# Window scores of a two-layer decoder contracted over 32 rows of the array instead of 128

## The edit

One plain copy of the keys per stream takes the place of the four masked ones. Queries and keys of a score product are cut to the 32 rows of the head group. The fill of the padding and the semaphore counts follow. The masked queries, the additive window mask product, the number of products and the rounds stay.

```diff
-        KP = [[view(q, 8576, W + S), view(w, 5120, W + S), view(q, 6912, W + S), view(q, 10620, W + S)]
-              for q, w in zip(arena_q, arena_w)]
+        KP = [view(a, 8576, W + S) for a in arena_q]
...
-        a_sp, a_vwc, a_tanh = signals("a_copied", 6, 1, 1)
+        a_sp, a_vwc, a_tanh = signals("a_copied", 3, 1, 1)
...
-        kp_zero = signal("window_zeroed", 4)
+        kp_zero = signal("window_zeroed", 1)
...
                     inv_std(1, s)
-                    for g in range(4):
-                        pool.memset(KP[s][g][:, 0:W], 0.0).then_inc(kp_zero[s].sem, 1)
+                    pool.memset(KP[s][:, 0:W], 0.0).then_inc(kp_zero[s].sem, 1)
...
                     pe.wait_ge(a_qm[s].sem, a_qm[s].at(turn, 1))
-                    pe.wait_ge(a_sp[s].sem, a_sp[s].at(turn, 5))
+                    pe.wait_ge(a_sp[s].sem, a_sp[s].at(turn, 2))
...
-                    pe.wait_ge(a_sp[s].sem, a_sp[s].at(turn, 6))
+                    pe.wait_ge(a_sp[s].sem, a_sp[s].at(turn, 3))
...
-                        pe.wait_ge(kp_zero[s].sem, kp_zero[s].at(turn, 4))
+                        pe.wait_ge(kp_zero[s].sem, kp_zero[s].at(turn, 1))
...
-                        half, g = v // 4, v % 4
+                        half, r = v // 4, slice(32 * (v % 4), 32 * (v % 4) + 32)
                         mm(bank(s, 0), winq[:], winmask[:, half * P:(half + 4) * P], stop=False)
                         for u in range(8):
                             n = 8 * half + u
                             for h in range(4):
-                                m = mm(bank(s, 0)[32 * h:32 * h + 32, u * 64:(u + 1) * 64], Qm[s][:, n, h],
-                                       KP[s][g][:, n * W:(n + 2) * W], start=False)
+                                m = mm(bank(s, 0)[32 * h:32 * h + 32, u * 64:(u + 1) * 64], Qm[s][r, n, h],
+                                       KP[s][r, n * W:(n + 2) * W], start=False)
...
-                    for g in range(4):
-                        act.activation(KP[s][g][:, W:], bank(s, 1), ACT.Identity,
-                                       scale=con["group"][:, g:g + 1]).then_inc(a_sp[s].sem, 1)
+                    copy(KP[s][:, W:], bank(s, 1)).then_inc(a_sp[s].sem, 1)
```

## What the kernel has to compute

```python
def _local_window_attn(Q, K, V):            # W = 32, D = 8
    nb = Sx // W
    Qb = Q.reshape(Bx, H, nb, W, D)
    Kp = jnp.pad(K, ((0, 0), (0, 0), (W, 0), (0, 0))).reshape(Bx, H, nb + 1, W, D)
    Vp = jnp.pad(V, ((0, 0), (0, 0), (W, 0), (0, 0))).reshape(Bx, H, nb + 1, W, D)
    Kw = jnp.concatenate([Kp[:, :, :-1], Kp[:, :, 1:]], axis=3)
    Vw = jnp.concatenate([Vp[:, :, :-1], Vp[:, :, 1:]], axis=3)
    ...
    sc = jnp.einsum('bhnid,bhnjd->bhnij', Qb, Kw) / np.sqrt(D).astype(np.float32)
    sc = jnp.where(mask[None, None], sc, -jnp.inf)
    p = jax.nn.softmax(sc, axis=-1)
    out = jnp.einsum('bhnij,bhnjd->bhnid', p, Vw)
```

## The kernel as it stood

| quantity | value |
|---|---|
| time, median of 3 runs | 1166.74 us (1163.71 to 1173.88) |
| span of the profiled execution | 1172.6 us |
| TensorE (PE) busy | 1035.9 us, 88% |
| weight loads (PEld) busy | 688.9 us, 59% |
| DVE busy | 696.4 us, 59% |
| ScalarE (ACT) busy | 487.6 us, 42% |
| GpSimd (POOL) busy | 78.3 us, 7% |

### One profiled run, no edit

One profiled execution on the slowest core, in us unless ns is written; L12 is line 12 of the kernel. 1 busy time (PEld: TensorE's weight loads), 2 busy tenths in 40 slices (PEclk: granted clock), 3 DMA queues, 4 the chain that ended last, 5 costly groups with the idle time before them and its releaser, 6 DMA issues.

```text
span 1172.6 us, 23348 instructions
## 1 busy us (share of the span) xinstructions
PE 1035.9 (88%) x8935; PEld 688.9 (59%) x8967; DVE 696.4 (59%) x1766; ACT 487.6 (42%) x1354; POOL 78.3 (7%) x167
## 2 busy tenths in 40 slices
PE   4879799999998977888687979999999989678895
PEld 2646456666665655555455454666666737546555
DVE  4787655655554364765669783456556444646655
ACT  3533244544542034764354323344445320366631
POOL 2110100000000000000112120000000001000011
PEclk9978999999999998998989799699999999999977
DMA  7000000000000000000000000000000000000000
GB/s 186 4 2 2 1 1 1 1 2 1 2 1 1 1 1 1 2 1 1 23 23 4 1 1 1 1 2 1 2 1 1 1 1 1 1 0 2 1 1 18
DMA packets 14567, 8.73 MB, mean 7 GB/s; under 512 B 5817, under 2 KB 13782, under 8 KB 14454
## 3 DMA queue, kind: packets, MB, share of 16 engines
q1 hardware_dynamic: 14006, 7.14, 2.3%
q10 hardware_dynamic: 256, 0.05, 0.0%
q0 software_dynamic: 192, 0.01, 0.0%
HBM read 6.15 MB, written 1.05 MB: 6 GB/s over the span
## 4 chain that ended last, share of the span: by engine, by line
PE 71%; DVE 15%; ACT 7%; issue 4%; DMA 1%; POOL 1%; SPq 0%; DVEq 0%; ACTq 0%; POOLq 0%
PE PS L511 58%; PE PS L698 5%; ACT arena_q L1166 4%; PE PS L726 2%; PE PS L724 2%; DVE mx L1553 2%; PE PS L597 2%; DVE bn L1310 1%; PE PS L844 1%; DVE mx L1367 1%; DVE arena_w L1372 1%; DVE x_tm L1320 1%; POOL rstd L444 1%; DVE arena_q L1383 1%; ACT arena_w L1074 1%
## 5 line engine op out<-in xcount | busy, mean ns | idle before, releaser
L511 PE MATMUL PS<-arena_q 128*32 128x64 f32 (+3 forms) x2368 | 326.0, 312 | 16.1 <-ACT arena_q L1012 5.8
L511 PEld LDWEIGHTS PS<-arena_q 128*32 128x32 f32 (+2 forms) x2368 | 166.8, 139 | 129.9 <-issue 108.8
L1012 ACT ACTIVATE arena_w<-PS 128x384 f32<-128x384 f32 (+3 forms) x244 | 113.4, 466 | 202.3 <-PE PS L726 186.3
L1436 DVE TENSOR_REDUCE mx<-PS 128x1 f32<-128x666 f32 x128 | 109.0, 851 | 84.3 <-PE PS L511 82.2
L511 PE MATMUL PS<-arena_w,arena_q 128*64 128x128 f32 (+5 forms) x3328 | 155.7, 271 | 1.2
L511 PEld LDWEIGHTS PS<-arena_w,arena_q 128*64 128x64 f32 (+4 forms) x3328 | 129.9, 124 | 18.6 <-issue 17.7
L1444 DVE COPY arena_w<-PS 128x384 f32<-128x384 f32 x128 | 71.1, 556 | 77.8 <-PE PS L698 77.6
L1166 ACT ACTIVATE arena_q<-PS,nb 128x154 f32<-128x154 f32 x256 | 96.4, 393 | 47.5 <-DVE nb L1555 47.3
L1110 ACT ACTIVATE arena_q<-PS,nb 128x666 f32<-128x666 f32 x128 | 104.5, 817 | 22.9 <-DVE nb L1437 16.6
L1012 ACT ACTIVATE arena_q<-PS 128x512 f32<-128x512 f32 (+6 forms) x72 | 43.2, 622 | 95.7 <-PE PS L511 87.3
L1553 DVE TENSOR_REDUCE mx<-PS 128x4 f32<-128x616 f32 x64 | 51.1, 798 | 46.4 <-PE PS L511 45.4
(11 more groups left out here) (248 smaller groups left out, 1496.7 us busy)
## 6 DMA issues: line engine op xcount, KB each, us to landing
x_tm<-in_x SPq DMA_DIRECT2D x4, 256.0 KB, 5.3
c_w<-in_L_ffn_weights SPq DMA_DIRECT2D x2, 512.0 KB, 6.7
out_x<-result SPq DMA_DIRECT2D x4, 256.0 KB, 2.9
table<-in_table SPq DMA_DIRECT2D x1, 834.0 KB, 4.5
b_wkv<-in_L_xattn_Wkv SPq DMA_DIRECT2D x1, 512.0 KB, 6.9
arena_w<-in_table SPq DMA_DIRECT2D x1, 320.0 KB, 6.7
c_tm<-in_ctx SPq DMA_DIRECT2D x4, 77.0 KB
arena_w<-in_L_ffn_W_fc SPq DMA_DIRECT2D x1, 256.0 KB, 5.0
```

Source lines behind the costliest of these rows:

```text
L511: return pe.matmul(out_, lhsT, rhs, start=start, stop=stop, skip_group_check=True)
L1012: return act.activation(dst, src, ACT.Copy)
L1436: own(s, dve.tensor_reduce(mx[s][:, u:u + 1], PS[s][:, 0:NK], AX, ALU.max))
```

## Timing with the edit

Change in run time: +2.7%.

The change makes the kernel slower: 1201.08 us median (1199.22 to 1203.03) against 1170.31 us in the same comparison, a ratio of 1.027 with a 95% interval of 1.0204 to 1.0336. The forecast was 1165 us, between 1154 and 1212: the time lies in the range, on the side that had been given 0.31. Medians are of all executions of a kernel; the ratios leave out an execution that took over 1.5% longer than the kernel's shortest.

The account below looks back on a forecast made before the run. The prediction took TensorE to bound the preparation and DVE the window rounds. Savings of 0 to 1 us per turn and 0 to 2 us in all gave 0 to 4 us off 1166.7, likeliest 1165 us, between 1154 and 1212.

Parts of the forecast that it names:

- likeliest case: Whole kernel: the clock stays and 0 to 4 us come off 1166.7 us, likeliest 1165 us.
- the fall of the clock: Window rounds, rival: 32 rows count as less activity, clock 1.00 to 0.50, about 1220 us; about three chances in ten.
- argument against: Against a falling clock in the window rounds: the 64-row cross attention scores run at 1.00.
- The price of the fall: Window rounds at clock 0.50: each of 32 half-rounds grows by about 1.7 us, time about 1220 us.
- The score batch itself: Window rounds: 64 records with 32 rows take 1.05 to 1.12 us, against 1.10 us with 128.
- The preparation: Key preparation: 8 us less ScalarE work in all, but TensorE never waits for it; 0 to 1 us saved per turn.
- The slack of DVE: Steady window rounds: DVE, busy 11.66 of 12.00 us, bounds a round pair; a shorter batch saves 0 to 2 us in all.

## Afterwards

### Why the prediction was wrong

**The main cause.** The change made the kernel 2.7% slower (1201.08 against 1170.31 us) because score products of 32 rows let TensorE's granted clock fall from 1.00 (2.4 GHz) to 0.50 (1.2 GHz) from the third score batch of a turn on. The window rounds, eight for each of the two streams, grew from 40.4 to 55.8 us in the first turn and from 40.2 to 55.8 us in the second, 31 us in all. With the rows cut to 32 and the four masked key copies kept, the kernel took 1199.48 us; with the one plain copy and 128 rows it took 1167.28 us, a ratio of 0.9995 (0.9963 to 1.0027) to the kernel before (that run adds up the scores of all four head groups, so only its time counts). So the rows are the whole of it, within what these times resolve.

**The step that failed.** The prediction's likeliest case was that the clock would stay, with 0 to 4 us saved in sum. It had named the fall of the clock, "if a quarter of the array at work counts as less activity than the whole", and gave it about three chances in ten. Its argument against was that 64-row scores of the cross attention run at 1.00. That observation holds, and for the rounds too: with 64 rows contracted they took 40.6 us a turn in the profiled execution, at a mean clock of 0.98, and the kernel 1167.46 us. The step from 64 to 32 rows was the false one. What 64 rows do said nothing about 32, as the prediction itself noted. The measured time lies inside the forecast's range only by luck: the range ended at 1212 us, below the 1220 us that the prediction gave to a fallen clock, and the fall cost less than that.

**The price of the fall.** Forecast at about 1.7 us for each of 32 half-rounds (one score batch of one stream with what belongs to it), 54 us, and a time of about 1220 us. It was 31 us / 32, about 0.97 us on average. Two errors make the difference. The forecast in effect doubled the 1.9 us of TensorE work in a half-round, and not all of it doubles: at half the clock a score batch went from 1.10 to 1.93 us and the transposes from 0.66 to 1.11 us. So a steady half-round lasts 3.33 us, which is 1.28 us more than 2.05 us: its chain is 1.93 us of scores, 1.05 us of transposes and 0.36 us in which the window mask product runs, whose record this profile lacks. And not all half-rounds were steady ones: the first two batches of a turn still ran at the full clock, and the kernel before spent 40.36 us on 16 half-rounds, 2.52 us each, since in some of the later ones DVE also worked on the values of the windows (1.17 and 2.02 us a time) while TensorE waited. A slower TensorE costs nothing there until it has used up that wait.

**The score batch itself.** Forecast at 1.05 to 1.12 us with 32 rows. The first batches of a turn, still at the full clock, took 1.10 and 1.09 us, against 1.10 us with 128 rows and 1.10 us with 64. This was right: rows do not set the pace of these products at the full clock. The Trainium skill, page "TensorE: Matmul & The Clock Gate", section "Why this matters for your kernels", says the same, that a single 32-row product takes the time of a 128-row one; the trace agrees at 1.10 us for a batch of 64 records with either, and shows beside it what the rows do to the clock.

**The preparation.** Forecast: 8 us less of ScalarE in two turns, and 0 to 1 us a turn in the time. In the first turn ScalarE's busy time from 21 to 38 us went from 12.17 to 8.45 us, 3.7 us less, TensorE's stayed at 16.85 us, and the plain copy with 128 rows made no difference in time. This was right: TensorE did not wait for the copies.

**The slack of DVE.** Forecast: DVE binds the rounds, so a faster score batch would pay nothing. No run made the batch faster, so this was not tried; at the full clock DVE was busy 11.66 of 12.00 us, which fits it. But there was as little slack on the other side: TensorE's part of a half-round, about 1.9 of 2.05 us, was nearly as long, so that a halved clock made TensorE the limit at once, and DVE fell to 7.58 of 12.00 us.

**What decides the clock.** With two more mask products of 128 rows per batch added to the changed kernel the time fell by 22 us to 1179.06 us, and in the profiled execution the window rounds ran at 0.98 in one turn and at 0.67 in the other, in 43.6 and 62.3 us. With two more of 32 rows, of as many columns and as many products, it rose to 1226.25 us, and TensorE sat at 0.50 while it was busy 12.00 of 12.00 us. The Trainium skill, page "TensorE: Matmul & The Clock Gate", section "What's actually happening", says that a monitor sets the clock by how busy the engine has been of late. By the profile's measure of busy time the traces here do not bear this out. The kernel with one plain copy and 128 rows held 1.00 with 11.19 us busy of 12.00 us; the kernel before with its score rows alone cut to 32 ran at 0.50 with all 12.00. In their first 4.00 us of window rounds, at full clock, the two were busy alike, 3.21 and 3.20 us, and only the one with 32 rows then lost the clock. Here the rows decided.

**What stays open.** The runs do not show where between 64 and 32 rows the limit lies, nor whether it would be the same with other work around it. They do not separate rows from cells of the array either, since no run changed the columns of the weights. With 64 rows two of ten executions took 1181.34 and 1187.41 us and were not profiled. Three mask products stood at the edge, as their two turns show. The latent rounds of the kernel before, with 64-row scores, began at 0.50 after a stretch in which TensorE was busy 1.09 of 4.00 us (72 to 76 us), and stayed there from 76 to 96 us while it was busy 19.42 of 20.00 us; what kept them there was not tried.

### What to carry to other kernels

When contracted rows are cut without fewer instructions, nothing is saved on TensorE, and its clock may be lost: here the same 64 records took 1.10 us with 32, 64 or 128 rows at the full clock, and 1.93 us after 32-row batches had brought the clock down. Rows that only hold zeros are not waste to be cleaned up if the product costs the same: 128 rows with masked keys held 1.00 in the steady rounds, as 128 and 64 rows of plain keys did, where 32 rows ran at 0.50. Look at products that the change does not touch: when their duration moves too (the transposes, 0.66 to 1.11 us), it is the clock.

### What the runs showed of the hardware that was not expected

- The granted clock can stay at 0.50 with TensorE busy 12.00 of 12.00 us, when most of its products use 32 rows.
- Two kernels busy alike at full clock (3.20 and 3.21 us of 4.00 us) part there: the one with 32 rows falls to 0.50, the one with 128 stays at 1.00.
- Zeros in the contracted rows count like values: masked keys and plain ones, both with 128 rows, ran at 1.00 in the steady rounds, in 1166.94 and 1167.28 us.
- Between 128 and 64 rows the median did not change (1167.28 and 1167.46 us), though two of ten executions with 64 rows took over 1180 us; the fall came between 64 and 32 rows (1201.08 us).
- Near the limit the same program takes either way from turn to turn: 43.56 us and 62.34 us for the same rounds in one execution.
